# Attention and a mixture of experts: the last stage spread over five engines

## The chip, the cores and the metric

The kernel runs on one core of a Trainium2 chip. The metric is the time of one execution on the device in microseconds (us). The core has five engines that run side by side, each with its own queue of instructions: TensorE (PE in the profile, PEld for its loads of weights), VectorE (DVE), ScalarE (ACT), GpSimd (POOL) and SyncE (SP), which issues most transfers. They wait for one another by semaphores only.

## The reference

One transformer block on x of 32 x 256 tokens with 128 channels: windowed attention with 16 heads, a residual and a layer norm, then a layer of eight experts of which each token uses its two best, a residual and a layer norm. The change concerns what follows the experts:

```python
def _layernorm(x, axis=-1, eps=1e-05):
    m = jnp.mean(x, axis=axis, keepdims=True)
    v = jnp.var(x, axis=axis, keepdims=True)
    return (x - m) / jnp.sqrt(v + eps)
...
    top_w, top_idx = jax.lax.top_k(logits, TOP_K)
    top_w = jax.nn.softmax(top_w.astype(jnp.float32), axis=-1).astype(x.dtype)
    combine = jnp.zeros((t, e), x.dtype).at[jnp.arange(t)[:, None], top_idx].add(top_w)
    h = jax.nn.gelu(jnp.einsum('td,edf->tef', xf, w1) + b1, approximate=False)
    y = jnp.einsum('tef,efd->ted', h, w2) + b2
    out = jnp.einsum('ted,te->td', y, combine)
...
x = _layernorm(x + _L0_attn_ref(...), axis=-1)
x = _layernorm(x + _L0_ffn_ref(...), axis=-1)
```

## The kernel before

Tokens lie on the 128 partitions, in 64 tiles of 128 tokens (`TILES`). The kernel has three stages, one behind the other.

In the attention stage a step handles one tile; the steps of different tiles are interleaved by hand on each engine. It leaves the first layer norm's result in `Y` (on chip, all tiles) and scatters each token's row into `xs` in DRAM, sorted by expert. Some operations of this stage serve below as measures: the projections of keys and queries (L917, L920, an fp32 product of 128x512 on TensorE), the layer norm of a tile (L731 on VectorE), the split of the weights and the addition of the bias on GpSimd (L483 to L491).

In the expert stage 71 steps of 256 tokens each read rows from `xs`, run the two layers of one expert and scatter the results into `zs` in DRAM: row k * 8192 + token for a token's k-th expert (k is 0 or 1). Which row a result goes to comes from a table of token numbers, the columns `T_TOK` of `tab`, filled in `constants()`.

The combine stage begins when all scatters have landed. It works on 16 chunks (`CHUNKS`) of four tiles (`CH`). For each chunk SP loads both experts' rows into `zin` (two loads of 256 KB, L449). VectorE computes z0 * w0 + Y into `zsum` (L878), adds z1 * w1 (L884), takes the statistics of each row (L888), and aggregates them to mean and variance (L902). GpSimd adds eps (L544) and raises to the power -1/2 (L546). VectorE then subtracts the mean and multiplies by the root (L898), for the chunk before the one whose statistics it has just taken; SP stores the 256 KB (L453). `zin`, `zsum`, `yout` and the small buffers are two deep. The order on each engine is what is written in `chunk_steps`: six chunks written out, a loop over two chunks at a time, and the rest; there is no scheduler. `reach(engine, semaphore, n)` makes an engine wait until a semaphore stands at n.

The buffers of the stage lie in `area`, which earlier stages used; `late` gives out pieces of it. The PSUM banks `pS` and `pT` (two each) serve the stages ahead and are idle in the combine stage.

Of the kernel before, what the change touches and what calls it, by code (L numbers as in the profile page):

```python
# [7 lines left out]
ALU = mybir.AluOpType  # L8
# [3 lines left out]
P = 128  # L12
# [42 lines left out]
CHUNKS = TILES // CH  # L55
T_TOK, T_BASE, T_REV, T_SLOT = 0, TILES, TILES + NE, TILES + 2 * NE
# [34 lines left out]
def build(nc, x, xT_in_dram, wq, wk, wv, wo, bq, bk, bv, bo, gate_w, w1, b1, w2, b2, c_ident, c_seen, c_mask, c_tri, c_tab, out):  # L91
# [3 lines left out]
    with ctx:  # L95
# [108 lines left out]
        zin = late(2 * TOPK * CH * D, "p (b k n d) -> p b k n d", b=2, k=TOPK, n=CH)  # L204
        zsum = late(2 * CH * D, "p (b n d) -> p b n d", b=2, n=CH)
        st2 = sb("st2", [P, 2, CH, 6])
        mv2 = sb("mv2", [P, 2, CH, 2])
        var2 = sb("var2", [P, 2, CH])
        rstd2 = sb("rstd2", [P, 2, CH])
        yout = late(2 * CH * D, "p (b n d) -> p b n d", b=2, n=CH)  # L210
# [90 lines left out]
        z_in = [sem("z_in_even"), sem("z_in_odd")]  # L301
        z1_done = sem("z1_done")
        z2_done = sem("z2_done")
# [3 lines left out]
        rstd2_done = sem("rstd2_done")  # L307
        yout_done = sem("yout_done")
        yout_out = [sem("yout_out_even"), sem("yout_out_odd")]
# [27 lines left out]
        def chunk_steps(eng, step):  # L337
            by_twos(eng, step, CHUNKS)

        @block.sync  # L340
        def _(sp):
# [99 lines left out]
            zs_t = zs.rearrange("(k t p) d -> p k t d", k=TOPK, p=P)  # L441

            def chunk(i, u):
                c = 2 * i + u
                if in_chunks(c):
                    at = fixed(sp, c * CH)
                    reach(sp, z2_done, CH * (c - 1))
                    for k in range(TOPK):
                        sp.dma_start(zin[:, u, k, :, :], zs_t[:, k, bass.ds(at, CH), :]).then_inc(z_in[u], 16)  # L449
                if in_chunks(c - 2):  # L450
                    at = fixed(sp, (c - 2) * CH)
                    reach(sp, yout_done, c - 1)
                    sp.dma_start(out_t[:, bass.ds(at, CH), :], yout[:, u, :, :]).then_inc(yout_out[u], 16)  # L453
            chunk_steps(sp, chunk)
            for n in range(2):
                sp.wait_ge(yout_out[n], 16 * CHUNKS // 2)

        @block.gpsimd
        def _(pool):
# [79 lines left out]
            def root(i, u):  # L539
                c = 2 * i + u - 1  # L540
                w = 1 - u
                if in_chunks(c):
                    reach(pool, mv2_done, c + 1)
                    nc.gpsimd.tensor_tensor(var2[:, w, :], mv2[:, w, :, 1], view(eps[:, :], [[0, CH]]), ALU.add).then_inc(var2_done, 1)  # L544
                    reach(pool, var2_done, c + 1)
                    nc.gpsimd.tensor_tensor(rstd2[:, w, :], var2[:, w, :], view(neg_half[:, :], [[0, CH]]), ALU.pow).then_inc(rstd2_done, 1)  # L546
            chunk_steps(pool, root)

        @block.scalar
        def _(act):  # L550
# [85 lines left out]
            expert_steps(expert)  # L636

        @block.vector
        def _(dve):
# [231 lines left out]
            def combine(i, u):  # L871
                c = 2 * i + u
                if in_chunks(c):
                    reach(dve, z_in[u], 32 * (i + 1))
                    reach(dve, yout_done, c - 1)
                    for n in range(CH):
                        t = c * CH + n
                        nc.vector.scalar_tensor_tensor(out=zsum[:, u, n, :], in0=zin[:, u, 0, n, :], scalar=wts[:, bass.ds(t, 1), 0],  # L878
                                                       in1=Y[:, bass.ds(t, 1), 0:D].rearrange("p a d -> p (a d)"),
                                                       op0=ALU.mult, op1=ALU.add).then_inc(z1_done, 1)  # L880
                    for n in range(CH):
                        t = c * CH + n
                        reach(dve, z1_done, t + 1)
                        nc.vector.scalar_tensor_tensor(out=zsum[:, u, n, :], in0=zin[:, u, 1, n, :], scalar=wts[:, bass.ds(t, 1), 1],  # L884
                                                       in1=zsum[:, u, n, :], op0=ALU.mult, op1=ALU.add).then_inc(z2_done, 1)
                    for n in range(CH):
                        reach(dve, z2_done, c * CH + n + 1)
                        nc.vector.bn_stats(st2[:, u, n, :], zsum[:, u, n, :]).then_inc(st2_done, 1)  # L888
                g, w = c - 1, 1 - u

                if in_chunks(c):
                    reach(dve, st2_done, CH * (c + 1))
                if in_chunks(g):
                    reach(dve, rstd2_done, g + 1)

                    reach(dve, yout_out[w], 16 * (i if u else i - 1))
                    for n in range(CH):
                        last = nc.vector.tensor_scalar(yout[:, w, n, :], zsum[:, w, n, :], mv2[:, w, n, 0:1], rstd2[:, w, n:n + 1], ALU.subtract, ALU.mult)  # L898
                    last.then_inc(yout_done, 1)
                if in_chunks(c):  # L900
                    for n in range(CH):
                        last = nc.vector.bn_aggr(mv2[:, u, n, :], st2[:, u, n, :])  # L902
# [220 lines left out]
```

## Time and profile before

| | us |
|---|---|
| median of 3 runs | 748.15 (743.45 to 752.96) |
| the profiled execution | 748.56 |
| its span, first to last instruction | 746.7 |
| TensorE busy in the span | 572.1 (77%) |
| VectorE busy | 522.2 (70%) |
| GpSimd busy | 392.6 (53%) |
| ScalarE busy | 364.0 (49%) |

The shares are means over stages that differ. The attention stage lasts until about 430 us, the expert stage until about 664 us, the combine stage from there to the end. What a change in one stage is worth has to be read in that stage's slices and rows. TensorE's granted clock has two levels, 2.4 GHz (10 tenths) and 1.2 GHz (5 tenths).

### The profile page before, as it was taken

The page shows a single profiled execution, that of the slowest core. Times are in us where ns is not written, and L with a number is a line of the kernel's source. Part 1 is how long each engine was busy: PE and PEld are TensorE (multiplying, and loading weights), DVE is VectorE, ACT ScalarE, POOL GpSimd, SP SyncE. Part 2 cuts the span into 40 slices and gives each one's busy share as a digit, 9 for nine tenths or more (in the row PEclk, how much of TensorE's full clock was granted, in tenths as well). Part 3 has the DMA queues.
Part 4 walks back from the last instruction along what each step waited for, and adds up shares of the span by engine and source line. Part 5 has one row for each costly group of instructions (what it writes and reads, how often), then busy time and mean ns, then how long its engine had stood idle before and what let it go on. Part 6 is the DMA issues. An engine that isn't in the chain of part 4 may idle for free.

```text
span 746.7 us, 26535 instructions
## 1 busy us (share of the span) xinstructions
PE 572.1 (77%) x10164; PEld 419.7 (56%) x10227; DVE 522.2 (70%) x1602; ACT 364.0 (49%) x788; POOL 392.6 (53%) x412
## 2 busy tenths in 40 slices
PE   3889979899798998898984079999999999930000
PEld 1456646566465665565653058888888888820000
DVE  3254775756657667776678548888888888839997
ACT  1456536555365555455541056777777777710000
POOL 6107748735244353476437616666666667842222
PEclk9999989989899999999998569999999999975555
DMA  2274212333122331233201367777778777725554
GB/s 76 77 235 129 73 40 71 89 93 93 48 85 91 95 98 56 72 106 117 71 21 38 102 214 260 261 266 267 264 258 277 259 262 262 259 68 155 169 169 126
DMA packets 96671, 107.70 MB, mean 144 GB/s; under 512 B 12690, under 2 KB 79253, under 8 KB 96551
## 3 DMA queue, kind: packets, MB, share of 16 engines
q1 hardware_dynamic: 87910, 88.99, 36.8%
q0 software_dynamic: 8640, 17.06, 7.5%
q8 instruction: 82, 1.34, 0.8%
q14 instruction: 39, 0.31, 0.1%
HBM read 31.27 MB, written 23.37 MB: 73 GB/s over the span
## 4 chain that ended last, share of the span: by engine, by line
PE 47%; DVE 22%; ACT 11%; issue 11%; SPq 4%; DMA 4%; POOL 1%; DVEq 1%; POOLq 0%; ACTq 0%
PE pT L970 9%; ACT area L633 7%; PE pS L960 6%; PE pO L1073 6%; DVE area L863 5%; PE pC L932 5%; PE pO L988 5%; PE pS L976 3%; DVE area L861 3%; PE pC L920 3%; PE pC L917 2%; ACT E L597 2%; PE pS L955 2%; DVE area L898 2%; PE pM L997 2%
## 5 line engine op out<-in xcount | busy, mean ns | idle before, releaser
L534 POOL DMA_INDIRECT zs<-E,dst x142 | 151.0, 1063 | 88.4 <-DVE dst L868 62.2
L507 POOL DMA_INDIRECT xs<-Y,pos x128 | 125.4, 980 | 113.4 <-PE pS L960 40.7
L591 ACT COPY PT<-pT 128x512 f32<-128x512 f32 x128 | 74.9, 586 | 127.0 <-PE pT L970 127.0
L1073 PE MATMUL pO<-area 128*128 128x128 f16 x1704 | 110.7, 219 | 0.0
L1073 PEld LDWEIGHTS pO<-area 128*128 128x128 f16 x1704 | 101.3, 98 | 0.1
L684 DVE TENSOR_REDUCE nmax<-pS 128x8 bf16<-128x512 f32 x128 | 88.1, 688 | 11.6 <-PE pS L960 10.9
L970 PE MATMUL pT<-ident,E 128*128 128x128 f32 x512 | 89.3, 300 | 0.0
L863 DVE SCALAR_TENSOR_TENSOR area<-area 128x1024 f16<-128x1024 f32 x71 | 87.0, 1226 | 2.4
L597 ACT ACTIVATE E<-pS 128x512 f32<-128x512 f32 x128 | 76.2, 598 | 4.1 <-PE pS L976 3.2
L970 PEld LDWEIGHTS pT<-ident,E 128*128 128x128 f32 x512 | 57.3, 148 | 28.9 <-issue 28.0
L861 DVE TENSOR_SCALAR area<-area 128x1024 f16<-128x1024 f32 x71 | 49.5, 698 | 32.8 <-ACT area L633 32.8
L988 PEld LDWEIGHTS pO<-VB,PT 128*32 128x32 f32 x4096 | 45.4, 113 | 48.0 <-issue 46.2
L960 PE MATMUL pS<-area,Q 96*32 96x256 f16 x1024 | 54.3, 291 | 16.0 <-issue 8.9
L615 ACT ACTIVATE xh<-pC 128x256 f16<-128x256 f32 x71 | 27.3, 384 | 69.7 <-PE pC L1046 69.7
L988 PE MATMUL pO<-VB,PT 128*32 128x18 f32 x4096 | 58.3, 188 | 0.3 <-ACT PT L591 0.2
L633 ACT ACTIVATE area<-pS,area 128x256 f32<-128x256 f32 x144 | 56.6, 475 | 2.3 <-PE pS L1059 0.3
L633 ACT ACTIVATE area<-pT,area 128x256 f32<-128x256 f32 x140 | 55.0, 475 | 3.3 <-PE pT L1059 1.3
L678 DVE TENSOR_TENSOR Y<-pM,Y 128x136 f32<-128x136 f32 x64 | 18.8, 293 | 52.6 <-PE pM L998 49.8
L1059 PE MATMUL pS<-xh,area 128*128 128x256 f16 x288 | 54.3, 277 | 0.0
L1059 PE MATMUL pT<-xh,area 128*128 128x256 f16 x280 | 52.8, 277 | 0.0
L976 PE MATMUL pS<-nmax,ident 128*128 128x512 bf16 x128 | 50.7, 396 | 2.3 <-DVE nmax L684 2.3
L574 ACT COPY VB<-pC 64x512 f32<-64x512 f32 x64 | 37.2, 582 | 23.9 <-PE pC L932 22.4
(149 smaller groups left out, 1073.9 us busy)
## 6 DMA issues: line engine op xcount, KB each, us to landing
area<-wall SPq DMA_DIRECT2D x71, 546.0 KB
E<-xs SPq DMA_DIRECT2D x71, 132.0 KB, 2.7
area<-zs SPq DMA_DIRECT2D x32, 256.0 KB, 3.1
area<-k_nat SPq DMA_DIRECT2D x192, 32.0 KB
Q<-q_nat SPq DMA_DIRECT2D x48, 128.0 KB
xT<-xT_in_dram SPq DMA_DIRECT2D x16, 256.0 KB
Y<-x SPq DMA_DIRECT2D x16, 256.0 KB, 4.6
wall<-w SPq DMA_DIRECT2D x8, 512.0 KB
```

Source lines behind the costliest of these rows:

```text
L507: nc.gpsimd.indirect_dma_start(xs, bass.IndirectOffsetOnAxis(ap=pos[:, c, t:t + 1], axis=0), Y[:, t, 0:ROW], None).then_inc(rows_out[t % B ...
L534: nc.gpsimd.indirect_dma_start(zs, bass.IndirectOffsetOnAxis(ap=dst[:, u, n:n + 1], axis=0), zrow[:, v, n, :], None, bounds_check=TOPK * T ...
L591: nc.scalar.copy(PT[:, t % 2, a, :, :].rearrange("p j q -> p (j q)"), pT[:, a, :]).then_inc(probsT_done, 1)
L597: nc.scalar.activation(E[:, t % 2, a * 512:(a + 1) * 512], pS[:, a, :], ACT.Exp, scale=SCORE_SCALE).then_inc(exp_done, 1)
L633: last = nc.scalar.activation(G[:, w, c, :], bank[:, half, k * NT:(k + 1) * NT], ACT.Gelu, scale=1 / (UP * WUP), bias=b1_now[:, g % WBUFS, ...
L684: nc.vector.tensor_reduce(out=nmax[:, t % 2, a * HALF:(a + 1) * HALF], in_=pS[:, a, :].rearrange("p (h k) -> p h k", k=KEYS), axis=AX.X, o ...
L863: nc.vector.scalar_tensor_tensor(out=flat(Hl), in0=flat(G), scalar=UP, in1=flat(Hh), op0=ALU.mult, op1=ALU.subtract).then_inc(hl_done, 1)
L960: last = nc.tensor.matmul(pS[32 * j:32 * j + 32, a, half * GL * KEYS:(half + 1) * GL * KEYS], Q4[0:KC, g % 2, gh, c:c + WINDOW], KM[0:KC, ...
L970: last = nc.tensor.transpose(view(pT[:, a, :], [[P, NJ], [1, WINDOW]], hp * WINDOW), E[:, t % 2, k * P:(k + 1) * P], ident[:, :])
L988: last = nc.tensor.matmul(pO[32 * hp:32 * hp + 32, t % 2, (a * NJ + j) * OC:(a * NJ + j + 1) * OC], PT[:, t % 2, a, j, hp * WINDOW:(hp + 1 ...
L1059: last = nc.tensor.matmul(o, wts1[:, part, c * P:(c + 1) * P], xp[:, w, :], start=m == 0, stop=m == 2)
L1073: last = nc.tensor.matmul(o, hp[:, u, c, n * P:(n + 1) * P], wts2[:, part, c, :], start=False, stop=(c == FC - 1 and part == 0 and hp is Hl))
```

## The change

The combine stage is written anew, with all 16 chunks written out one by one.

TensorE now forms the sum: three fp32 products with the identity add `Y`, z1 and z0 into one PSUM bank, of which four are used in turn (`total`). Ahead of that GpSimd multiplies z1 by its weights, one instruction per chunk, and z0 is multiplied in place by ScalarE (two tiles) and VectorE (two tiles). VectorE takes the statistics from PSUM, aggregates, and adds eps; GpSimd computes the root; VectorE forms -mean * root; ScalarE applies root and that product to the sum in PSUM and writes `yout`.

On GpSimd the product of chunk c stands ahead of the root of chunk c-1. On VectorE the scaling of chunk c stands first, then the statistics of chunk c-1, then the product of mean and root of chunk c-2. On ScalarE the scaling of chunk c stands ahead of the output of chunk c-2. `zin` is four deep, `yout` and the small buffers three. A load (one of 512 KB for both experts) waits for the sum of the chunk four ahead of it, and SP issues the load of chunk c+4 ahead of the store of chunk c.

The rows of `zs` are ordered by partition first and tile second, so that a load finds a partition's four rows together, 2 KB; the token numbers in `tab` follow.

```diff
+ZBUFS, YBUFS, MBUFS, ZA = 4, 3, 3, 2
...
+        def total(c):
+            return (pS, pT)[c % 4 // 2][:, c % 2, :]
...
+            zs_t = zs.rearrange("(k p t) d -> p k t d", k=TOPK, p=P)
+            def load_chunk(c):
+                if in_chunks(c):
+                    reach(sp, sum_full, c - ZBUFS + 1)
+                    sp.dma_start(zin[:, c % ZBUFS, :, :, :], zs_t[:, :, c * CH:(c + 1) * CH, :]).then_inc(z_in[c % ZBUFS], 16)
+            def store_chunk(c):
+                if in_chunks(c):
+                    reach(sp, yout_done, c + 1)
+                    sp.dma_start(out_t[:, c * CH:(c + 1) * CH, :], yout[:, c % YBUFS, :, :]).then_inc(yout_out[c % YBUFS], 16)
+            for c in range(ZBUFS):
+                load_chunk(c)
+            for c in range(CHUNKS):
+                load_chunk(c + ZBUFS)
+                store_chunk(c)
...
+            for c in range(CHUNKS + 1):
                 if in_chunks(c):
+                    u = c % ZBUFS
+                    reach(pool, z_in[u], 16 * (c // ZBUFS + 1))
+                    nc.gpsimd.tensor_tensor(zin[:, u, 1, :, :], zin[:, u, 1, :, :], view(wts[:, c * CH:(c + 1) * CH, 1], [[TOPK, CH], [0, D]]),
+                                            ALU.mult).then_inc(z1_done, 1)
+                g = c - 1
+                if in_chunks(g):
+                    reach(pool, var2_done, g + 1)
+                    reach(pool, yout_done, g - MBUFS + 1)
+                    nc.gpsimd.tensor_tensor(rstd2[:, g % MBUFS, :], var2[:, g % MBUFS, :], view(neg_half[:, :], [[0, CH]]), ALU.pow).then_inc(rstd2_done, 1)
...
+            for c in range(CHUNKS + 2):
+                if in_chunks(c):
+                    u = c % ZBUFS
+                    reach(act, z_in[u], 16 * (c // ZBUFS + 1))
+                    for n in range(ZA):
+                        last = nc.scalar.activation(zin[:, u, 0, n, :], zin[:, u, 0, n, :], ACT.Identity, scale=wts[:, c * CH + n, 0:1])
+                    last.then_inc(z0a_done, 1)
+                g = c - 2
+                if in_chunks(g):
+                    w, v = g % YBUFS, g % MBUFS
+                    reach(act, nmr2_done, g + 1)
+                    reach(act, yout_out[w], 16 * (g // YBUFS))
+                    for n in range(CH):
+                        last = nc.scalar.activation(yout[:, w, n, :], total(g)[:, n * D:(n + 1) * D], ACT.Identity,
+                                                    scale=rstd2[:, v, n:n + 1], bias=nmr2[:, v, n:n + 1])
+                    last.then_inc(yout_done, 1)
...
+            for c in range(CHUNKS + 2):
                 if in_chunks(c):
...
+                    for n in range(ZA, CH):
+                        last = nc.vector.tensor_scalar(zin[:, u, 0, n, :], zin[:, u, 0, n, :], wts[:, c * CH + n, 0:1], None, ALU.mult)
+                    last.then_inc(z0b_done, 1)
+                g = c - 1
+                if in_chunks(g):
...
+                    reach(dve, sum_full, g + 1)
                     for n in range(CH):
...
+                        last = nc.vector.bn_stats(st2[:, v, n, :], total(g)[:, n * D:(n + 1) * D])
...
+                        last = nc.vector.bn_aggr(mv2[:, v, n, :], st2[:, v, n, :])
...
+                    nc.vector.tensor_scalar(var2[:, v, :], mv2[:, v, :, 1], EPS, None, ALU.add).then_inc(var2_done, 1)
+                g = c - 2
                 if in_chunks(g):
...
+                    nc.vector.scalar_tensor_tensor(out=nmr2[:, v, :], in0=mv2[:, v, :, 0], scalar=-1.0, in1=rstd2[:, v, :],
+                                                   op0=ALU.mult, op1=ALU.mult).then_inc(nmr2_done, 1)
...
+            for c in range(CHUNKS):
+                u = c % ZBUFS
+                reach(pe, yout_done, c - 3)
+                nc.tensor.matmul(total(c), ident[:, :], Y[:, c * CH:(c + 1) * CH, 0:D], start=True, stop=False)
+                reach(pe, z1_done, c + 1)
+                nc.tensor.matmul(total(c), ident[:, :], zin[:, u, 1, :, :], start=False, stop=False)
+                reach(pe, z0a_done, c + 1)
+                reach(pe, z0b_done, c + 1)
+                nc.tensor.matmul(total(c), ident[:, :], zin[:, u, 0, :, :], start=False, stop=True).then_inc(sum_full, 1)
...
-    tab = np.concatenate([(t[None] * P + r) / TOKENS, wide(e * REGION), wide(NE - e),
+    tab = np.concatenate([(r * TILES + t[None]) / TOKENS, wide(e * REGION), wide(NE - e),
```

VectorE in the combine stage, before: one chunk from its first multiply-add to the aggregation, in the order in which the queue holds them.

```order
L878 SCALAR_TENSOR_TENSOR area<-area,wts,Y 128x128 [waits yout_done,z_in_even]
L878 SCALAR_TENSOR_TENSOR area<-area,wts,Y 128x128 x3
L884 SCALAR_TENSOR_TENSOR area<-area,wts 128x128 [waits z1_done] x4
L888 BN_STATS st<-area 128x6 [waits z2_done] x4
L898 TENSOR_SCALAR area<-area,mv,rstd 128x128 [waits yout_out_odd,rstd2_done,st2_done]
L898 TENSOR_SCALAR area<-area,mv,rstd 128x128 x3
L902 BN_AGGR mv<-st 128x2 x4
```

The same engine now, for a chunk in the middle (lines are those of the changed kernel; all small buffers are now called `area`).

```order
L903 TENSOR_SCALAR area<-area,wts 128x128 [waits z_in_2]
L903 TENSOR_SCALAR area<-area,wts 128x128
L910 BN_STATS area<-pS 128x6 [waits sum_full]
L910 BN_STATS area<-pS 128x6 x3
L915 BN_AGGR area<-area 128x2 [waits nmr2_done,st2_done]
L915 BN_AGGR area<-area 128x2 x3
L919 TENSOR_SCALAR area<-area 128x4 [waits rstd2_done,mv2_done]
L925 SCALAR_TENSOR_TENSOR area<-area 128x4 [waits yout_done,rstd2_done]
```

The multiply-adds and the normalisation are gone; two scalings stand at the front, the statistics wait for TensorE, and the aggregation follows them directly.

GpSimd in the combine stage, before: the second chunk in the body of its loop (L68 and L325 are the loop's counting).

```order
L68 REGISTER_ALU
L544 TENSOR_TENSOR var<-mv,eps 128x4 [waits mv2_done]
L546 TENSOR_TENSOR rstd<-var,neg_half 128x4 [waits var2_done]
L325 REGISTER_ALU
L325 COMPARE_AND_BRANCH
```

GpSimd now, from the last scatter into the stage.

```order
L542 DMA zs<-E,dst 16384x128
L551 TENSOR_TENSOR area<-area,wts 128x512 [waits z_in_0]
L551 TENSOR_TENSOR area<-area,wts 128x512 [waits z_in_1]
L557 TENSOR_TENSOR area<-area,neg_half 128x4 [waits var2_done]
L551 TENSOR_TENSOR area<-area,wts 128x512 [waits z_in_2]
```

The root of a chunk (L557) now stands behind the next chunk's product (L551), and the product of the chunk after that stands behind this root.

## Rows read from the trace of the kernel before

**Rows 1.** Busy tenths in 40 slices of the span; PEclk is the granted clock.

```profile
PE   3889979899798998898984079999999999930000
...
PEclk9999989989899999999998569999999999975555
```

**Rows 2.** Table by stretches, the combine stage: length, busy time by engine, clock, DMA share.

```profile
669.80:744.10 74.30, 0.00 (x0) 0.00 (x0) 69.45 (x320) 0.00 (x0) 20.09 (x32) 0.50 0.53 157
```

**Rows 3.** Instructions in order of time, one chunk: start, length, engine, line.

```profile
685.99 1.10 DVE L878 SCALAR_TENSOR_TENSOR area<-area,wts,Y 128x128 f32<-128x128 f32 x4
...
686.45 1.01 POOL L546 TENSOR_TENSOR rstd<-var,neg_half 128x4 f32<-128x4 f32 x1
...
687.02 1.13 DVE L884 SCALAR_TENSOR_TENSOR area<-area,wts 128x128 f32<-128x128 f32 x4
688.07 0.86 DVE L888 BATCH_NORM_STATS2 st<-area 128x6 f32<-128x128 f32 x4
688.97 1.11 DVE L898 TENSOR_SCALAR area<-area,mv,rstd 128x128 f32<-128x128 f32 x4
690.00 0.37 DVE L902 BATCH_NORM_AGGREGATE mv<-st 128x2 f32<-128x6 f32 x4
...
690.45 0.20 POOL L544 TENSOR_TENSOR var<-mv,eps 128x4 f32<-128x4 f32 x1 [2.99 <-DVE mv L902]
```

**Rows 4.** In order of time: VectorE's first and last work of the stage.

```profile
669.81 1.14 DVE L878 SCALAR_TENSOR_TENSOR area<-area,wts,Y 128x128 f32<-128x128 f32 x4 [10.63 <-DMA area<-zs]
...
742.94 1.11 DVE L898 TENSOR_SCALAR area<-area,mv,rstd 128x128 f32<-128x128 f32 x4 [1.40 <-POOL rstd L546]
```

**Rows 5.** TensorE: fp32 products of 128x512 in time; weight loads; stretches around 310 us.

```profile
5.58 2.08 PE L917 MATMUL pC<-xT,Wk 128*128 128x512 f32 x2 [5.58 <-DMA xT<-xT_in_dram]
...
52.27 1.13 PE L917 MATMUL pC<-xT,Wk 128*128 128x512 f32 x2
53.23 0.38 PE L976 MATMUL pS<-nmax,ident 128*128 128x512 bf16 x1
...
310.30 1.82 PE L917 MATMUL pC<-xT,Wk 128*128 128x512 f32 x2
...
L917 PEld LDWEIGHTS pC<-xT,Wk x32: 186/189/338, 5.6 to 356.8; 128*128 128x128 f32 x32
...
308.70:311.90 3.20, 3.20 (x38) 1.49 (x37) 1.81 (x7) 1.09 (x2) 1.23 (x2) 0.53 0.15 47
312.20:314.20 2.00, 1.84 (x49) 1.47 (x50) 1.28 (x3) 1.13 (x2) 0.00 (x0) 1.00 0.00 0
```

**Rows 6.** GpSimd's groups by line: count, busy us, mean ns of one.

```profile
L491 POOL TENSOR_TENSOR Y<-Y,bias 128x512 f32<-128x512 f32 x16 | 20.7, 1293 | 14.1 <-ACT bias L584 13.9
...
L483 POOL TENSOR_TENSOR w_up<-wall,wup 128x512 f32<-128x512 f32 x16 | 16.7, 1044 | 31.4 <-DMA wall<-w 31.3
L546 POOL TENSOR_TENSOR rstd<-var,neg_half 128x4 f32<-128x4 f32 x16 | 16.3, 1019 | 1.2
```

**Rows 7.** In order of time: scaling of two tiles on VectorE, and GpSimd beside it.

```profile
101.69 0.60 DVE L731 TENSOR_SCALAR Y<-Y,mv,rstd 128x128 f32<-128x128 f32 x2
...
139.40 1.98 DVE L731 TENSOR_SCALAR Y<-Y,mv,rstd 128x128 f32<-128x128 f32 x2
...
140.23 1.05 POOL L483 TENSOR_TENSOR w_up<-wall,wup 128x512 f32<-128x512 f32 x1
```

**Rows 8.** Groups by line of ScalarE and VectorE: small operations, mean ns of one.

```profile
L633 ACT ACTIVATE area<-pS,area 128x256 f32<-128x256 f32 x144 | 56.6, 475 | 2.3 <-PE pS L1059 0.3
...
L580 ACT COPY E<-pO 128x128 f32<-128x128 f32 x1 | 0.3, 266 | 3.0 <-PE pO L940 3.0
...
L868 DVE TENSOR_SCALAR dst<-dst_f 128x2 uint32<-128x2 f32 x71 | 11.6, 164 | 0.0
```

**Rows 9.** Landing of transfers: the loads of zs (L449), then those of x (L346).

```profile
DMA to landing us min/median/max: 2.8/3.1/4.0
...
DMA to landing us min/median/max: 3.7/4.6/5.6
```

More of the change, by code:

```diff
@@ L300, in build @@
         zs_out = [sem(f"zs_out_{n}") for n in range(ZROWS)]
-        z_in = [sem("z_in_even"), sem("z_in_odd")]
+        z_in = [sem(f"z_in_{n}") for n in range(ZBUFS)]
+        z0a_done = sem("z0a_done")
+        z0b_done = sem("z0b_done")
         z1_done = sem("z1_done")
-        z2_done = sem("z2_done")
+        sum_full = sem("sum_full")
         st2_done = sem("st2_done")
@@ L307, in build @@
         rstd2_done = sem("rstd2_done")
+        nmr2_done = sem("nmr2_done")
         yout_done = sem("yout_done")
-        yout_out = [sem("yout_out_even"), sem("yout_out_odd")]
+        yout_out = [sem(f"yout_out_{n}") for n in range(YBUFS)]
         rows_out = [sem(f"rows_out_{n}") for n in range(BODY)]
@@ L440, in _ @@
                 sp.wait_ge(zs_out[n], 16 * NH * ((SLOTS + ZROWS - 1 - n) // ZROWS))
-            zs_t = zs.rearrange("(k t p) d -> p k t d", k=TOPK, p=P)
-            def chunk(i, u):
-                c = 2 * i + u
+            zs_t = zs.rearrange("(k p t) d -> p k t d", k=TOPK, p=P)
+            def load_chunk(c):
                 if in_chunks(c):
[L446 to L456, printed above, removed]
+                    reach(sp, sum_full, c - ZBUFS + 1)
[9 more added lines that the diff above has]
+                store_chunk(c)
+            for n in range(YBUFS):
+                sp.wait_ge(yout_out[n], 16 * ((CHUNKS + YBUFS - 1 - n) // YBUFS))
         @block.gpsimd
@@ L876, in combine @@
                     for n in range(CH):
[L877 to L880, printed above, removed]
+                        last = nc.vector.bn_stats(st2[:, v, n, :], total(g)[:, n * D:(n + 1) * D])
@@ L881, in combine @@
+                    last.then_inc(st2_done, 1)
+                    reach(dve, st2_done, g + 1)
+                    reach(dve, nmr2_done, g - MBUFS + 1)
                     for n in range(CH):
[L882 to L892, printed above, removed]
+                        last = nc.vector.bn_aggr(mv2[:, v, n, :], st2[:, v, n, :])
+                    last.then_inc(mv2_done, 1)
+                    reach(dve, mv2_done, g + 1)
@@ L899, in combine @@
[L899 to L902, printed above, removed]
-                    last.then_inc(mv2_done, 1)
-            chunk_steps(dve, combine)
+                    reach(dve, yout_done, g - MBUFS + 1)
+                    nc.vector.scalar_tensor_tensor(out=nmr2[:, v, :], in0=mv2[:, v, :, 0], scalar=-1.0, in1=rstd2[:, v, :],
+                                                   op0=ALU.mult, op1=ALU.mult).then_inc(nmr2_done, 1)
```

37 lines of the change are left out of this document (13 added, 24 removed).

## The prediction

> **What bounds the kernel now.** I read the busy share by slices first: the change touches only the last stage, the combine, and in its four slices TensorE is idle and its granted clock stands at 5 tenths, 1.2 GHz [rows 1]. The table by stretches gives that stage its size: from 669.80 to 744.10 us VectorE is busy 69.45 of 74.30 us, GpSimd 20.09, TensorE and ScalarE nothing, the DMA engines 0.53 of the time [rows 2]. Sixteen chunks in 74.3 us are 4.64 us each. The order of instructions inside one chunk shows why: the two multiply-adds start at 685.99 and 687.02, the statistics at 688.07, the normalisation at 688.97, the aggregation at 690.00, each group as the one ahead ends, while GpSimd's root product (1.01 us) lies beside them [rows 3]. So VectorE's own work sets the pace, and no wait does. The loads are asked for well ahead; only the first costs, since VectorE starts at 669.81 after 10.63 us without work [rows 4].
>
> **What goes, and what comes.** Of VectorE's chunk the two multiply-adds (1.10 and 1.13 us) and the normalisation (1.11 us) go [rows 3]. What each engine gets instead, per chunk:
>
> TensorE: three fp32 products of 128x512 with the identity. The key projection has that form: from its start at 52.27 to the next product at 53.23 are 0.96 us, with a last result after 1.13 us; at the low clock the pair lasts 2.08 us, so 1.91 from start to start [rows 5]. Three are 2.88 us at 2.4 GHz and 5.73 us at 1.2 GHz.
>
> GpSimd: a product of 128x512 and the root product. Its 128x512 forms last 1044 ns (a product with a repeated scalar) and 1293 ns (an addition in place); the new one is both, so I take 1.16 us, and 1.02 us for the root [rows 6]. With gaps of 0.05 and 0.08 that is 2.3 us.
>
> VectorE: two scalings (0.60 us the pair when nothing disturbs it [rows 7]), statistics 0.90 us to the next group, aggregation 0.37, plus 0.05 for the wait between [rows 3], and two small operations: 0.16 us for the variance, by the nearest form [rows 8], and about as much for the product of mean and root (0.25 with its waits). Sum 2.3 us. That the statistics now read PSUM is unpriced; I take the same 0.90, with 0 to 0.2 us more as the bound.
>
> ScalarE: six instructions of 128x128. A copy of that shape from PSUM lasts 266 ns, a gelu with a bias and twice the columns 475 ns [rows 8], so 1.6 to 2.9 us, and I take 1.8; this is beside TensorE's work except for the last four, 1.2 us, on the way to the end.
>
> The queue of SP: one load of 512 KB where there were two of 256 KB, with rows of 2 KB where they were of 512 B, and the store. The engines move a chunk in 0.53 x 4.64 = 2.5 us today [rows 2]; fewer, longer rows can hardly need more. This is hidden as long as a chunk takes over 2.5 us.
>
> The scattered writes of the expert stage go to other rows of zs. There TensorE shows 9 throughout [rows 1] and I cost that at nothing.
>
> **What is late next.** No engine's own sum but TensorE's 2.88 us is near 3, so the loops through several engines have to be worked out. On GpSimd chunk c+1's product stands behind chunk c-1's root product, and that waits for the variance. So one loop runs from the end of the product of chunk c-1 to the end of that of chunk c+1, two chunks further: wait 0.06, two products on TensorE 0.96 + 1.13, statistics 0.05 + 0.90, aggregation 0.42, variance 0.16, root 0.08 + 1.02, product 0.05 + 1.16. That is 5.99 us for two chunks, 3.0 per chunk. If the weights of one product are not loaded ahead of its wait, 0.19 us are added [rows 5]: 3.09. The ends: TensorE alone, 2.88; product at 1.29, both weight loads exposed and statistics 0.2 slower, 3.36. I take **3.1**, since TensorE leaves only 0.2 us free and one weight load behind a wait is likely.
>
> The start: the first data lands at 669.81 as today; product until 671.02; TensorE, with no work since the expert stage and at 1.2 GHz as through the whole stage today [rows 2], needs 0.06 + 1.91 + 2.08, until 675.07; statistics, aggregation and variance 1.53, until 676.60. Its next product, still slow, ends at 676.81 (674.90 + 1.91), the two after it at 678.90 if the clock has risen; then 1.53, the root 1.10 and the next product on GpSimd 1.21: the product of chunk 3 ends at 682.74. Twelve chunks at 3.1 make 719.94 for chunk 15. The end: 0.06 + 2.09 on TensorE, 1.53, 1.10, the small product 0.25, the four of ScalarE 0.05 + 1.20, and from the last store's release to the end of the span 2.65 as today (744.05, when the last normalisation ends, to 746.7 [rows 4]): 8.93 us, 728.87. The profiled execution took 748.56 with a span of 746.7, so 1.86 lie around it: 730.7, say **731 us**. Its 748.56 is 0.4 above the median of 748.15, and 2%, about the least that a measurement of this kernel tells from no change, lies at 733.2.
>
> With 2.88 to 3.36 per chunk this is 728 to 734; a clock that rises one chunk later adds up to 2.9. So the forecast's own range is 727 to 736.
>
> **Rivals.**
>
> First, a lock. The scaling of the same form on VectorE lasts 0.60 us for two; the pair that started at 139.40 took 1.98, and ended just behind a product of GpSimd of 128x512 that ended at 141.28 [rows 7]. So VectorE's scalings can be held up by GpSimd's product, and both are now in every chunk. In my loop they miss each other: VectorE does the small product and the scalings, 0.8 us, right behind the variance, while GpSimd does the root for 1.02 us, and only then its product begins. For this speaks that today's multiply-adds, which run beside the root product, do not become longer by it (686.45 to 687.46 covers parts of two groups of 1.10 and 1.13, as long as the rest [rows 3]). If the scalings come behind the product all the same, the loop closes within one chunk: 0.60 + 0.90 + 0.42 + 0.16 + 1.10 + 1.21 = 4.39 us, product of chunk 15 at 735.4, time 746.2: no change. It decides once the root gives less than some 0.5 us of cover, the time in which the second scaling has begun.
>
> The Trainium skill, SBUF — State Buffer, section "SBUF: two separate sides", says that VectorE (in a two-port mode or with two SBUF inputs) and GpSimd share a pair of ports, and that whichever starts first has it for the whole instruction while the other waits. By that rule the root product would hold the pair too and the scalings would always come late: the 746 of this rival. The row of GpSimd's product agrees with it, those of the root product do not, which is why I give it the smaller chance.
>
> Second, the loads. A load is issued behind the store of the chunk five earlier; its data lets VectorE scale, and only then come the statistics that lead to a store three chunks on. So three chunks last at least 0.40 (an issue) + landing + 0.60 + 1.53 + 0.25 + 1.25 = landing + 4.0. Today's loads land in 2.8 to 4.0 us; the second of two 256 KB loads of x, issued right behind the first, in 3.7 to 5.6 [rows 9]. With 4.6 the loop asks for 2.9 and is hidden; it decides from 5.3. At 7 us, 3.7 per chunk, 738.
>
> Third, slower than before: TensorE stays at 1.2 GHz. Nothing in this trace is a long run of fp32 products alone. Against it: from 308.70 to 311.90 the clock was low, most of the work was fp32 with a key projection of 1.82 us at the end, and the next stretch had the full clock [rows 5]. If it does stay low, TensorE is the bound with 5.73 per chunk, the last sum ends at 675.07 + 15 x 5.73 = 761.0, then 1.53 + 1.10 + 0.25 + 1.25 + 2.65: time 769.6. It becomes slower than before once a chunk takes over 4.59, a product over 1.53 us.
>
> **How the numbers follow.** Forecast 0.62; lock 0.14; loads 0.12; low clock 0.07; something not seen 0.05, mostly slower. Of the forecast's 727 to 736 some three quarters lie below 733.2: 0.47, and 0.01 for less than 727, so faster 0.48. Slower by over 2% (above 763) is the low clock and a little: 0.08. Within 2%: 0.44. The range 726 to 746 holds the forecast, the loads' rival and most of the lock's, 0.82 in all; above it lies the low clock.
>
> **What would show it.** The combine stage is some 59 us long, with TensorE busy and its clock at 9 or 10 tenths in it after the first two chunks; starts of GpSimd's product are 3.1 us apart and its wait before the root is for the variance; VectorE's scalings keep 0.60 the pair. Wrong would be: scalings of over a microsecond and 4.4 between chunks (lock); waits for zin on VectorE (loads); pairs of products of 1.9 us late in the stage (clock); or an expert stage that became longer.

## The result, and the profile after

| | kernel before | changed kernel |
|---|---|---|
| median of 10 runs each | 748.53 us (742.14 to 754.32) | 726.62 us (719.52 to 732.98) |
| ratio, 95% interval | | 0.9708 (0.9658 to 0.9757) |
| profiled execution, span | 748.56, 746.7 | 735.14, 733.3 |
| combine stage, first work on data to end of span | 76.89 | 57.02 |
| expert stage, start of first product to start of last scatter | 233.01 | 231.28 |

Faster by 2.9%: 4.4 us below the forecast of 731, 0.6 above the lower end of the range 726 to 746, and 0.4 below the forecast's own range of 727 to 736. The profiled execution lies above its median because everything ahead of the expert stage took 7.9 us longer in it (that stage's first product starts at 439.04, before at 431.11), with code that the change does not touch; over the fourteen profiles of this case that point lies between 423.17 and 439.04. So I compare the stages themselves.

Two lines of the page by slices, to be held against [rows 1]: TensorE's busy tenths and its granted clock.

```profile
PE   3889978989899898898889209999999999993995
PEclk9999989989999999999998657999999999998899
```

The table by stretches, the combine stage, columns as in [rows 2] (PE, PEld, DVE, ACT, POOL, clock, DMA share, GB/s):

```profile
676.28:733.30 57.02, 45.23 (x94) 17.94 (x94) 35.46 (x192) 33.58 (x96) 32.65 (x32) 0.92 0.68 207
```

VectorE's 69.45 us have become 35.46, and no engine is full: TensorE, the busiest, has 45.23 of 57.02. So what sets the pace is a loop with waits in it. The list of waits for the same stretch (us in all, times, longest) names two candidates:

```profile
POOL area L557 <- DVE area L919: 19.5, 15, 4.3
DVE area L903 <- DMA area<-zs: 16.4, 11, 10.9
```

GpSimd waits for the variance ahead of its root product, as forecast. But VectorE waits for loads too; 10.9 us of that are the first load, which before took about as long [rows 4], and 5.5 us are ten waits within the stage, where there were three of 1.24 us together. The stage in order of time, first its start:

```profile
676.28 2.65 DVE L903 TENSOR_SCALAR area<-area,wts 128x128 f32<-128x128 f32 x4 [10.89 <-DMA area<-zs]
676.33 2.33 POOL L551 TENSOR_TENSOR area<-area,wts 128x512 f32<-128x512 f32 x2 [5.03 <-DMA area<-zs]
677.52 2.07 PE L1105 MATMUL pS<-area,ident 128*128 128x512 f32 x2 [9.63 <-POOL area L551]
...
679.38 1.91 PE L1108 MATMUL pS<-area,ident 128*128 128x512 f32 x2
681.09 1.92 PE L1103 MATMUL pS<-Y,ident 128*128 128x512 f32 x2
...
682.80 1.15 PE L1105 MATMUL pS<-area,ident 128*128 128x512 f32 x2
...
683.78 1.02 PE L1108 MATMUL pS<-area,ident 128*128 128x512 f32 x2
...
684.64 1.02 PE L1103 MATMUL pT<-Y,ident 128*128 128x512 f32 x2
```

Three fp32 products (x2 is one product) go at the low clock: the granted clock is 0.50, that is 1.2 GHz, from 677.52 to 682.80, and 0.97 behind that. Then one product takes 0.86 us from start to start (683.78 to 684.64). Here GpSimd's product and VectorE's scalings are released by the same landing, and four scalings last 2.65 us; an undisturbed pair takes 0.48. Next, chunks 6 to 8 in the middle:

```profile
694.12 0.51 SPq L451 DMA_DIRECT2D area<-zs  x1
...
694.73 1.01 POOL L557 TENSOR_TENSOR area<-area,neg_half 128x4 f32<-128x4 f32 x1 [0.56 <-DVE area L919]
...
695.36 0.48 DVE L903 TENSOR_SCALAR area<-area,wts 128x128 f32<-128x128 f32 x2 [0.64 <-DMA area<-zs]
...
697.83 1.01 POOL L557 TENSOR_TENSOR area<-area,neg_half 128x4 f32<-128x4 f32 x1 [1.08 <-DVE area L919]
...
698.88 1.36 DVE L903 TENSOR_SCALAR area<-area,wts 128x128 f32<-128x128 f32 x2 [1.05 <-DMA area<-zs]
698.92 1.04 POOL L551 TENSOR_TENSOR area<-area,wts 128x512 f32<-128x512 f32 x1
...
700.17 0.88 DVE L910 BATCH_NORM_STATS2 area<-pT 128x6 f32<-128x128 f32 x4
...
701.08 0.38 DVE L915 BATCH_NORM_AGGREGATE area<-area 128x2 f32<-128x6 f32 x4
...
701.49 0.17 DVE L919 TENSOR_SCALAR area<-area 128x4 f32<-128x4 f32 x1
701.57 0.16 DVE L925 SCALAR_TENSOR_TENSOR area<-area 128x4 f32<-128x4 f32 x1
701.74 1.01 POOL L557 TENSOR_TENSOR area<-area,neg_half 128x4 f32<-128x4 f32 x1 [1.77 <-DVE area L919]
701.76 0.48 DVE L903 TENSOR_SCALAR area<-area,wts 128x128 f32<-128x128 f32 x2
701.77 1.50 ACT L661 ACTIVATE area<-pS,area 128x128 f32<-128x128 f32 x4 [1.82 <-DVE area L925]
...
703.30 0.38 SPq L456 DMA_DIRECT2D out<-area  x1
703.72 0.51 SPq L451 DMA_DIRECT2D area<-zs  x1
```

This is the loads' loop without a gap: chunk 7's load is asked for at 694.12; its data lets VectorE scale at 698.88; then, in VectorE's order, come chunk 6's statistics and variance and chunk 5's small product, ScalarE's four for chunk 5, its store at 703.30, and behind that chunk 10's load at 703.72: 9.60 us for three chunks, 0.88 of them by a held pair of scalings. That pair, at 698.88, lasts 1.36 us beside a product of GpSimd that began at the same time (this is what I call held); the pairs at 695.36 and 701.76, both begun beside a root product, last 0.48. GpSimd's products for chunk 3 and for chunk 15:

```profile
687.45 1.04 POOL L551 TENSOR_TENSOR area<-area,wts 128x512 f32<-128x512 f32 x1
...
723.08 1.04 POOL L551 TENSOR_TENSOR area<-area,wts 128x512 f32<-128x512 f32 x1
```

From start to start 35.63 / 12 = 2.97 us per chunk.

My theory after this: the loads' loop, which the prediction held to be hidden, sets the pace (9.60 / 3 = 3.20 us with a held pair, 8.72 / 3 = 2.91 without), with GpSimd's loop right behind it. The rivals: GpSimd's loop alone, as predicted; or the held scalings.

### The profile page after: what moved, and what is told of

Its sections match the earlier page's. It is cut to its first block, busy times and chain, and to the rows that moved or that the text cites. A ratio compares the mean times of both kernels' runs of the same rounds, so it can differ in the third digit from the quotient of the medians.

```text
span 733.3 us, 26472 instructions
## 1 busy us (share of the span) xinstructions
PE 620.7 (85%) x10260; PEld 439.4 (60%) x10323; DVE 488.7 (67%) x1474; ACT 397.4 (54%) x884; POOL 405.0 (55%) x412
## 3 DMA queue, kind: packets, MB, share of 16 engines
q8 instruction: 83, 1.36, 0.8%
## 4 chain that ended last, share of the span: by engine, by line
PE 45%; DVE 15%; issue 12%; ACT 11%; SPq 7%; DMA 6%; POOL 4%; ACTq 0%; POOLq 0%
PE pT L992 9%; ACT area L643 6%; PE pS L982 6%; PE pO L1095 5%; DVE area L890 5%; PE pO L1010 4%; PE pC L954 4%; SPq L377 3%; PE pS L998 3%; POOL zs L542 3%; DVE area L888 3%; DMA Q<-q_nat 3%; PE pC L939 2%; PE pC L942 2%; DMA area<-zs 2%
## 5 line engine op out<-in xcount | busy, mean ns | idle before, releaser
L992 PE MATMUL pT<-ident,E 128*128 128x128 f32 x512 | 91.1, 305 | 0.7 <-ACT E L607 0.7
L584 ACT COPY VB<-pC 64x512 f32<-64x512 f32 x64 | 37.2, 582 | 22.3 <-PE pC L954 20.7
```

The costliest lines, as they stand in the source:

```text
L992: last = nc.tensor.transpose(view(pT[:, a, :], [[P, NJ], [1, WINDOW]], hp * WINDOW), E[:, t % 2, k * P:(k + 1) * P], ident[:, :])
```

## The experiments

Pace is the mean distance between starts of GpSimd's product, chunk 3 to 15; stage is from VectorE's first scaling to the end of the span. There is one profiled execution of each kernel, so a difference of about a microsecond in the stage is read only together with its rows.

| kernel | stage, us | pace, us |
|---|---|---|
| changed kernel | 57.02 | 2.97 |
| six input buffers | 55.69 | 2.86 |
| root product two behind | 58.10 | 3.25 (3.13 from chunk 5 on) |
| both | 51.18 | 2.61 (2.575 from chunk 4 on) |
| small product first | 64.08 | 3.53 |
| the same, half of GpSimd's product | 57.42 | 3.10 |
| old rows of zs, two loads | 54.39 | 2.85 |
| new rows, two loads | 55.00 | 2.86 |
| small buffers two deep | 55.90 | 2.93 |

**Six input buffers.**

```
-ZBUFS, YBUFS, MBUFS, ZA = 4, 3, 3, 2
+ZBUFS, YBUFS, MBUFS, ZA = 6, 3, 3, 2
```

> Six input buffers instead of four, so that a load is asked for behind the store of the chunk seven earlier, not five. The measure is the distance between starts of GpSimd's product, from chunk 3 to chunk 15, in the changed kernel 35.63 / 12 = 2.97 us, and the length of the combine stage, 57.0 us from the first scaling to the end of the span. Loads theory (a load behind a store, its landing, the scaling, the next chunk's statistics, the small product, the four of ScalarE and the store close a loop of three chunks, 8.9 us): the loop now spans five chunks, VectorE's waits for the loads (16.4 us in all, 10.9 of them for the first) nearly all go, and GpSimd's loop with its measured terms is next: some 2.87 us per chunk, stage 55.5 to 56. GpSimd theory (the prediction's loop binds already): no change, 2.95 to 3.0, stage 57. Lock theory (the scalings that start with GpSimd's product and last 1.3 us set the pace): data is there earlier, the scalings run beside the root product, and none lasts over 0.6 us after the start; the pace as under the loads theory.

34.36 / 12 = 2.86 us (685.66 to 720.02) and 55.69 us, as the loads theory has it; of VectorE's waits for loads only the first is left, and no later pair of scalings is longer than 0.48:

```profile
DVE area L903 <- DMA area<-zs: 11.0, 1, 11.0
```

The steps alternate between 2.58 and 3.15, 5.73 for two chunks: GpSimd's loop, 2.86 per chunk, which the prediction put at 3.09. So the loads, and the scalings that they set beside GpSimd's product, cost 1.3 us of the changed kernel's stage.

**The root product two behind, with four buffers.** It cuts GpSimd's loop.

```
-            for c in range(CHUNKS + 1):
+            for c in range(CHUNKS + 2):
...
-                g = c - 1
+                g = c - 2
                 if in_chunks(g):
                     reach(pool, var2_done, g + 1)
```

> Four input buffers as in the changed kernel; on GpSimd the root product of a chunk comes behind the product two chunks on, not one, so that GpSimd's product no longer waits for statistics and the prediction's loop is cut. GpSimd theory: TensorE's 2.58 us (three products of 0.86) are next, stage 52 to 53. Loads theory: its loop of 8.9 us for three chunks stands, 2.95 to 3.1 per chunk, stage 57 to 58. Lock theory: products of GpSimd start as soon as data lands, together with the scalings, so nearly every pair of scalings lasts 1.3 us, and the pace is 3.1 or more.

Slower per chunk, 3.25; one step of 5.07 behind the start is in that, and from chunk 5 on it is 3.13. Had GpSimd's loop been the bound alone, this would have been the cure. Of the fourteen pairs of scalings after the start eight are now held, as they start with the product, both released by the same landing; for example:

```profile
693.23 1.36 DVE L903 TENSOR_SCALAR area<-area,wts 128x128 f32<-128x128 f32 x2 [0.33 <-DMA area<-zs]
693.27 1.04 POOL L551 TENSOR_TENSOR area<-area,wts 128x512 f32<-128x512 f32 x1 [1.20 <-DMA area<-zs]
```

The loads' loop with a held pair in every round would be the 9.60 / 3 = 3.20 of the changed kernel's rows, without one 2.91; 3.13 lies between: loads and held scalings together.

**Both edits.**

> Both edits: six input buffers, and the root product behind the product two chunks on. Loads theory and GpSimd theory together: both loops are open, TensorE's three products are the bound, 2.58 to 2.65 us per chunk, stage 52 to 53. Lock theory: scalings and GpSimd's products now drift against each other, some pairs of scalings last 1.3 us; with 2.1 us of other work on VectorE in a chunk that still fits, so up to 2.9, stage 55 to 56. Were the DMA engines the bound (they are busy 0.68 of the changed kernel's stage, 1.9 us per chunk of 2.97), 2.6 to 2.7 would stand as well, and their share would be over 0.75.

51.18 us, 5.8 less than the changed kernel. From chunk 4 on a chunk takes 2.575 us, three products of TensorE with no gap:

```profile
691.08 1.02 PE L1105 MATMUL pT<-area,ident 128*128 128x512 f32 x2
...
691.91 0.47 DVE L903 TENSOR_SCALAR area<-area,wts 128x128 f32<-128x128 f32 x2
691.93 1.02 PE L1108 MATMUL pT<-area,ident 128*128 128x512 f32 x2
692.00 1.05 POOL L557 TENSOR_TENSOR area<-area,neg_half 128x4 f32<-128x4 f32 x1 [0.51 <-DVE area L919]
...
692.79 1.02 PE L1103 MATMUL pS<-Y,ident 128*128 128x512 f32 x2
```

From 680.15 to 711.00 us TensorE is busy without a gap and the DMA engines 0.83 of the time, so TensorE is the bound. Both loops stood close together, and either edit alone only uncovered the other. The scalings kept 0.47, beside the root product.

**The order on VectorE undone:** the small product of mean and root ahead of the next chunk's statistics (the block at L921 to L926 moved ahead of that at L905).

> The order of the change undone on VectorE: the small product of mean and root of a chunk stands ahead of the next chunk's statistics, as the normalisation did before, instead of behind them; four input buffers, GpSimd as in the changed kernel. Loads theory: the store no longer waits for the next chunk's statistics, the loop falls by some 1.5 us to 7.4 for three chunks, 2.5, and GpSimd's loop is next: 2.87, stage 55.5 to 56, with VectorE's waits for the loads mostly gone. GpSimd theory: VectorE waits for the root product ahead of the statistics, but that product is over by the time that the sum is full, so no change or up to 0.2 us more per chunk, 2.97 to 3.15.

Neither theory had this: 3.53 us per chunk, 7 us more of stage. Chunk by chunk the trace reads the same:

```profile
698.97 1.01 POOL L557 TENSOR_TENSOR area<-area,neg_half 128x4 f32<-128x4 f32 x1 [1.52 <-DVE area L926]
...
699.95 1.04 POOL L551 TENSOR_TENSOR area<-area,wts 128x512 f32<-128x512 f32 x1
700.01 0.99 DVE L910 SCALAR_TENSOR_TENSOR area<-area 128x4 f32<-128x4 f32 x1 [0.74 <-POOL area L557]
700.93 0.88 DVE L917 BATCH_NORM_STATS2 area<-pS 128x6 f32<-128x128 f32 x4
...
701.84 0.38 DVE L922 BATCH_NORM_AGGREGATE area<-area 128x2 f32<-128x6 f32 x4
...
702.25 0.17 DVE L926 TENSOR_SCALAR area<-area 128x4 f32<-128x4 f32 x1
...
702.50 1.01 POOL L557 TENSOR_TENSOR area<-area,neg_half 128x4 f32<-128x4 f32 x1 [1.51 <-DVE area L926]
```

The end of a root product releases two instructions at once: GpSimd's next product and VectorE's small one. The small one, 0.16 us elsewhere, lasts 0.99 and ends when the product does. Root, held small product, statistics, aggregation, variance: 702.50 - 698.97 = 3.53, a loop of one chunk. It is the prediction's first rival, at another instruction and at 3.53 instead of 4.39.

**The same with half of GpSimd's product,** to tell whether the 0.99 are the product's or its own (operands `zin[:, u, 1, 0:CH // 2, :]` and the two weights that belong to them; this kernel leaves the weights out of the other half).

> The kernel with the small product of mean and root ahead of the statistics (3.53 us per chunk), with GpSimd's product made over half the columns only, 128x256 instead of 128x512; the other half of the second expert's rows enters the sum without its weight. That small product, 0.16 us elsewhere, lasted 0.99 us there, beside GpSimd's product of 1.04. Lock theory (VectorE's instruction is held until GpSimd's ends): GpSimd's product lasts some 0.53 us, the small product 0.48, the loop of root, held product, statistics, aggregation and variance falls by 0.5 to 3.0 us per chunk, stage 57 to 58 us. If the 0.99 us are the small product's own (its wait for the root, its place in the queue, its operands): 0.99 stays, and the pace stays at 3.5, since GpSimd's product is not in that loop otherwise.

```profile
691.81 0.61 POOL L551 TENSOR_TENSOR area<-area,wts 128x256 f32<-128x256 f32 x1
691.87 0.57 DVE L910 SCALAR_TENSOR_TENSOR area<-area 128x4 f32<-128x4 f32 x1 [0.73 <-POOL area L557]
```

GpSimd's product fell by 0.43 us, VectorE's 128x4 instruction by 0.42, the pace by 0.43, to 3.10: the hold lasts as long as GpSimd's product.

**The old rows of zs, and two loads** (`(k t p) d` instead of `(k p t) d`, the table's old numbering, one load for each k), and **the new rows with two loads** (the last alone).

> The changed kernel with the old order of the rows of zs, so that a chunk comes in rows of 512 bytes and by two loads of 256 KB, as before; four input buffers. Loads theory: the pace is landing of the second load + 4.3 us over three chunks; a second load costs an issue more (0.5 us) and rows of 512 bytes move at most as fast, so 3.15 to 3.5 us per chunk instead of 2.97, stage 59 to 63. GpSimd theory: hidden, 2.95 to 3.0, stage 57. Lock theory: more pairs of scalings that start with the landing, and so with GpSimd's product, last 1.3 us.

> The changed kernel, new order of rows and all, with a chunk's load in two transfers of 256 KB instead of one of 512 KB; four input buffers. In the run with the old rows and two transfers the pace was 2.85 and not 3.15 or more as expected, and data was there 3.9 us after the first issue, not 4.1 to 4.8. If two transfers land sooner than one of the same size: data within 3.9 us of the first issue here too, 2.85 us per chunk (GpSimd's loop), stage 54 to 55. If it was the rows of 512 bytes that land sooner: data after 4.6 us or more, 2.95 to 3.1 per chunk, stage 57 to 58. GpSimd theory, by which loads never mattered: 2.97 as in the changed kernel, and the old rows' 2.85 stays unexplained.

The first went against every theory: 2.85, not slower but faster. The second shows why: the same pace with rows of 2 KB, so it is the two transfers. Landings of the loads, the changed kernel and then the one with two loads:

```profile
DMA to landing us min/median/max: 3.7/4.6/6.2
```

```profile
DMA to landing us min/median/max: 2.6/2.9/5.3
```

The second load's issue comes 0.5 us after the first's, so a chunk is there after some 3.4 instead of 4.6 us, the loads' loop falls by 1.2 to some 7.5, 2.5 per chunk, and GpSimd's 2.86 is what is left. In my expectation a transfer of half the size landed no sooner. Landings with the old rows are 3.2, with the new ones 2.9 (in the kernel before 3.1 and 2.9), so the rows seem to help a little; the joining of the two loads into one undid it. A landing is no fixed figure: the one load takes 3.8 us (median) in the run with the small product first, and 4.9 with both edits.

**The new rows alone, in the kernel before.**

> The kernel before with the new order of the rows of zs alone (the scattered rows go elsewhere, and a chunk's loads come in rows of 2 KB). The prediction costs both at nothing in that kernel: VectorE's own work is the bound there, so the combine stage stays at 76.9 us (69.81 to 746.7), within 0.3, and the stretch from the first gathered rows to the last scatter at 233.0 us, within 1. If the layout itself were worth something: a shorter first load, so some 0.5 to 1 us less of the wait ahead of the stage.

("69.81" there is a slip for 669.81.)

```profile
672.06:747.30 75.24, 0.00 (x0) 0.00 (x0) 69.41 (x320) 0.00 (x0) 20.45 (x32) 0.50 0.51 158
```

75.24 instead of 76.89, 1.65 less, and not nothing: VectorE's work is the same, but the three waits for loads within the stage, 1.24 us together in the kernel before, are gone, and with them smaller gaps at the same place (L878). The expert stage took 232.86, as before.

**Small buffers two deep** (`ZBUFS, YBUFS, MBUFS, ZA = 4, 2, 2, 2`).

> The changed kernel with the small buffers and the output buffers two deep instead of three. Loads theory: root product, aggregation and ScalarE's four then wait for a chunk whose output was made or stored a whole chunk (2.97 us) earlier; the stores land in 2.4 us, so nothing changes: 2.95 to 3.0 us per chunk, stage 56.5 to 57.5. Rival: ScalarE waits for the landing of the store two chunks back, which comes behind its issue by 2.4 to 2.9 us, and that closes a new loop (four on ScalarE 1.5 + issue 0.4 + landing 2.9 = 4.8 us for two chunks), still hidden at 2.4 per chunk, unless stores land later behind the loads: from 4.0 us on it would show as waits of ScalarE for the stores, and 3.1 to 3.3 per chunk.

55.90 us, 2.93 per chunk, no wait of ScalarE for a store: the third buffers are worth nothing here. It is 1.1 us less than the changed kernel, with loads that landed in 4.2 us (median) instead of 4.6, and with one held pair after the start instead of three:

```profile
706.80 1.37 DVE L903 TENSOR_SCALAR area<-area,wts 128x128 f32<-128x128 f32 x2 [0.96 <-DMA area<-zs]
706.85 1.04 POOL L551 TENSOR_TENSOR area<-area,wts 128x512 f32<-128x512 f32 x1
```

Up to chunk 11 its pace is 2.84, about that of GpSimd's loop; the last steps, around this pair, are 2.93, 3.79, 2.12 and 3.56. So one load that lands late costs about 1 us. That nothing but the spread of the loads made the difference is argued, not shown.

**TensorE's start.** Both edits of the third run, and the products with Y for chunks 0 to 3 ahead of the first data; then the same products three times over, which is the edit shown (each round starts the sums afresh, so the first two are without use).

```
+            for n in range(3):
+                for c in range(4):
+                    nc.tensor.matmul(total(c), ident[:, :], Y[:, c * CH:(c + 1) * CH, 0:D], start=True, stop=n < 2)
             for c in range(CHUNKS):
                 u = c % ZBUFS
-                reach(pe, yout_done, c - 3)
-                nc.tensor.matmul(total(c), ident[:, :], Y[:, c * CH:(c + 1) * CH, 0:D], start=True, stop=False)
+                if c > 3:
...
```

> Six input buffers and the root product behind the product two chunks on, as in the fastest run so far (51.2 us of combine stage, 2.575 per chunk, bound by TensorE), and the four products of the identity with Y for chunks 0 to 3 ahead of the loop, while the first load is under way. If TensorE's work from the first data on is the bound: three of its 47 products there go, 3 x 0.86 = 2.6 us, stage some 48.6 us. If the clock at 1.2 GHz after the idle stretch costs as much as before, the first products behind the data still last 1.91 us. If the start is held by the landing of the loads and the scalings (VectorE's first four last 2.65 us) rather than by TensorE, less: 49.5 to 51.

> As the run before, but the four products with Y are made three times over (each starts the sum afresh, so nothing changes in the result): twelve products of 0.86 us, 10.3 us, which fill most of the time in which TensorE would wait for the first data. If TensorE works until shortly ahead of the first data, its granted clock is then still at 2.4 GHz, and the two or three slow products at the start (1.91, 1.71 and 1.28 us in the run of six buffers with the root product behind) fall to 0.86: 2.3 us less than the run before where TensorE is the bound there, stage 46 to 47. If the first scalings bind, nothing: the same as the run before. If the clock falls all the same: the same as well, with products of 1.9 us to be seen.

Once: 50.84 us, only 0.3 less. TensorE then stood idle for 7.14 us, in which the granted clock falls (0.70 in the mean), and four products behind the data were slow (0.55 from 672.80 to 679.48), as against three before:

```profile
672.80 2.08 PE L1108 MATMUL pS<-area,ident 128*128 128x512 f32 x2 [7.14 <-POOL area L551]
674.66 1.92 PE L1111 MATMUL pS<-area,ident 128*128 128x512 f32 x2
676.37 1.91 PE L1108 MATMUL pS<-area,ident 128*128 128x512 f32 x2
678.08 1.40 PE L1111 MATMUL pS<-area,ident 128*128 128x512 f32 x2
```

Three times over: 48.37, 2.5 us less, and none is slow; the granted clock is 1.00, 2.4 GHz, from 657.00 to 668.20:

```profile
666.26 1.88 PE L1102 MATMUL pT<-Y,ident 128*128 128x512 f32 x4
668.37 1.13 PE L1109 MATMUL pS<-area,ident 128*128 128x512 f32 x2 [0.23 <-POOL area L551]
669.34 1.02 PE L1112 MATMUL pS<-area,ident 128*128 128x512 f32 x2
```

So the low clock at the start costs 2.5 us, and products without any use take it away.

**All that helped:** six buffers, the root two behind, Y three times over, two loads.

> What helped, in one kernel: six input buffers, the root product behind the product two chunks on, the four products with Y three times over ahead of the first data, and a chunk's load in two transfers of 256 KB. TensorE's three products set 2.575 us per chunk after the first few chunks. The run with the first three of these had a combine stage of 48.4 us; the first data comes some 0.6 us sooner with the two transfers and its scalings last 1.3 instead of 2.65 us, so 47.5 to 48.5 us. Against the 57.0 us of the changed kernel that is 9 us less: 717 to 719 us, a ratio to the kernel before of 0.955 to 0.962, its interval below that of the changed kernel's (0.966 to 0.976) or touching it. If ten further issues on SP's queue delay the start or the stores: stage 49 to 50.

718.91 us median, ratio 0.9632 (0.9588 to 0.9676): the interval still overlaps the changed kernel's. Its stage took 48.93 us, 8.1 less than the changed kernel's, but no less than the 48.37 without the two loads: six buffers hide the landing, and at this pace of 2.52 a half lands after 3.9 us, not 2.9. Its expert stage took 233.2 in the profile, 1.9 more than the changed kernel's, with the same code.

## Why the prediction was right, and where it was not

The number held, narrowly; the reason given for the pace did not. The median lies below the forecast's own 727, for which the prediction gave 0.01, and what set the pace was in the main the loads' loop, a rival with a chance of 0.12. That the pace came near 3.1 all the same is luck: the two loops happened to lie within 0.1 us of each other. The forecast's own sum against the trace, all from the first data on:

| part | forecast | measured |
|---|---|---|
| until the product of chunk 3 ends | 12.93 | 12.21 |
| twelve chunks | 12 x 3.1 = 37.2 | 35.63 |
| tail | 8.93 | 9.18 |
| stage | 59.06 | 57.02 |

2.0 us less are here, and 1.7 in the expert stage, which the forecast left as it was; from the last scatter to the first data it is 0.3 more (5.96 against 5.69). 730.7 - 3.5 = 727.2, beside the median of 726.62; with an attention stage that varies by far more than that, so close an agreement is luck too.

- **What bounded the kernel before** was read rightly: with VectorE's multiply-adds and normalisation moved away, its 69.45 us fell to 35.46 and the stage by 19.9. That only the first load costs there was not quite so: the new rows alone took 1.65 us off that stage.
- **"What is late next" failed.** The prediction let GpSimd's loop bind at 3.09 and hid the loads' at 2.9. Without the loads GpSimd's loop takes 2.86 (six buffers). For two chunks that is 5.73, not 5.99 + 0.19 = 6.18. Its terms were a little too long: GpSimd's product 1.04, not 1.16; the fp32 product 0.86 from start to start, not 0.96; and the exposed weight load 0.11, not 0.19 (700.02 to 700.99, 0.97 after a wait for GpSimd). The loads' loop was put at landing + 4.0 and is landing + 3.96 (703.72 - 698.88 - 0.88), though ScalarE's four last 1.51 in it and not 1.25, and the pair of scalings 0.48 and not 0.60. So the loads decide from 3 x 2.86 - 3.96 = 4.6 us on, not from 5.3, and 4.6 is what they take (3.7 to 6.2): the step that failed is the size of GpSimd's loop, and by it the choice of what binds. The prediction's own lower end for a chunk, 2.88, would have given the same 4.6.
- **The lock**, the first rival, is real, and its condition was put rightly in kind: the root product does not hold the scalings, GpSimd's product does, to its end. In the changed kernel after the start it meets three of the fourteen pairs, since the order on VectorE puts the scalings beside the root unless data comes late. The cover that a pair needs is less than the 0.5 us of the prediction: the pair at 716.70, begun 0.22 us ahead of GpSimd's product, is held (1.34), the one at 695.36, 0.34 us ahead, is not. Where the order differs by one small instruction, the pace is 3.53, short of the 4.39 of that rival. The Trainium skill, SBUF — State Buffer, section "SBUF: two separate sides", says that whichever of the two engines starts first keeps the shared pair for the whole instruction. For the whole length of GpSimd's product the traces agree, down to a VectorE instruction of 128x4 with two inputs in SBUF (0.99 us beside 1.04, 0.57 beside 0.61); for the root product of 128x4 (1.01 us and more) they do not: the pairs at 701.76 and 707.61, which lie within it, keep 0.48. On which of the two starts first the rows are less clear: the small product is on record behind GpSimd's (700.01 and 699.95), but the held scaling at 698.88 is on record 0.04 us ahead of GpSimd's product, and in [rows 7] the second of the pair, the held one, starts at 139.66, ahead of the product at 140.23.
- **The loads** as a term of the sum: "fewer, longer rows can hardly need more" stands for the rows (2.9 against 3.2 us to landing) and is wrong for the time to landing of two transfers joined into one (4.6).
- **TensorE's clock** rose as forecast, after three slow products, and the third rival (769.6) did not come about. The statistics from PSUM last 0.88 to 0.89, against 0.86 before, 0.92 to the next group where 0.90 were taken.
- **The scattered writes, costed at nothing:** the expert stage is 1.7 us shorter. In the runs with the new rows it lasted 231.0 to 232.0 us ten times, but 232.9 (the kernel before with the new rows) and 233.2 (all that helped) as well; the kernels with the old rows took 232.8 and 233.0. Whether the rows are the cause stays open.

## What to carry to other kernels

When a bound is cut in two, work out every loop that closes through several engines, with both ends of each term, and see which of them cross; here two lay within 0.1 us of each other, and a cure for either alone gave little or did harm, while both together gave 5.8 us. Look at what one event releases on two engines at once: here, where VectorE and GpSimd were let go by the same landing or the same root product, VectorE's short instruction waited for GpSimd's product to end. Here the load in such a loop was there sooner when asked for in two halves, and left the loop when asked for further ahead.

## What was not expected of the hardware

In the changed kernel a load of 512 KB landed after 4.6 us (median), two of 256 KB issued 0.5 us apart after 2.9 each. A VectorE instruction over 128x4 was held for as long as a GpSimd product of 128x512 ran beside it (0.99 for 0.16). Twelve fp32 products, eight of them without use, from 657.62 until just ahead of the first product on data at 668.37, kept TensorE's clock up and gave 2.5 us back; four, followed by 7.14 us of idleness, did not.
